# Moving VectorE's output step between the two halves of each batch in three attention loops

## The chip, the core and the metric

The kernel runs as one program on one core of a Trainium2 chip. The metric is the device time of one execution in microseconds, as a median of several executions. Five engines work side by side and meet at semaphores: TensorE (PE) multiplies matrices into PSUM, VectorE (DVE) and ScalarE (ACT) do elementwise work and reductions, GpSimd (POOL) does slower elementwise work, and SyncE (SP) issues transfers. Each engine works through its own instructions in the order in which they are written.

## What is computed

The reference is a decoder of four layers with twelve sub-layers on x of 8 batches, 128 tokens and 128 features, each followed by a residual sum and a layer norm. Three sub-layers are attention with 16 heads of 8 features, and these are what the change touches:

```
# L1_xattn (here "x1"): keys and values from the context, mask over keys
scores = einsum('bhqd,bhkd->bhqk', q, k) / sqrt(8);  scores = where(mask, -1e15, scores)
attn = softmax(scores);  ctx = einsum('bhqk,bhkd->bhqd', attn, v);  return ctx @ Wo + bo
# L2_xattn (here "x2"): the same without a mask
# L2_ffn, first half (here "f2"): self attention with rotary embedding and a causal mask
```

The other sub-layers (mixtures of experts, a quantised feed-forward, recurrences, the first cross attention) run before, between and after these three and are not changed.

## The kernel before

Everything is written out by hand, without a scheduler: each engine has its own program in which the sub-layers follow one another, and semaphores are the only links. Activations lie feature-major in SBUF, with 128 features on the partitions and 1024 tokens along the free axis. What one sub-layer returns is the input of the next.

The three attention sub-layers share one set of functions, called with "x1", "x2" and "f2". Each has a loop over the 8 batches b, and within one batch over v = 0 and 1. One pair (b, v) is a wave, numbered w = 2b + v; it covers 8 of the 16 heads, so a [128 x 1024] block of scores in two PSUM banks. The scores of v = 0 always lie in banks 0 and 1, those of v = 1 in banks 2 and 3, and each v has one SBUF buffer `a_p[:, v]`. The steps of a wave are:

- TensorE `scores(b, v)` (L579 adds a mask in x1 and f2, L582 multiplies). It is issued one batch ahead: wave w + 2 after VectorE's step and ScalarE's exponential of wave w.
- VectorE `maxima(v, w)`: a reduction for the row maxima (L736), then scores minus maxima into `a_p` (L741), which raises `_z`. For w of 2 and more the second one waits until TensorE has turned wave w - 2 and GpSimd has taken its first sum of it.
- ScalarE `exps(v, w)` (L685): the exponential in place, raises `_p`.
- GpSimd (L783, L785, L789): three halving sums of the exponentials.
- TensorE `turn(v, w)` (L590): 8 transposes into banks 4 and 5, after ScalarE has copied the wave before out of them. ScalarE `copies(b, v, w)` (L694) brings them to `a_pt`.

Once per batch come these steps:

- VectorE `inverse(b)` (L748, L749, L750): the last reduction of the sums, a reciprocal, and a copy that repeats it over the features, `a_inv`.
- TensorE `turn_inverse(b)` (L615) transposes `a_inv` into PSUM and raises `_weighed`; ScalarE `spread_inverse(b)` (L690) copies it to `a_rec` and raises `_spread`.
- TensorE `weigh(b)` (L601): the weighted sum of the values, into bank 6 or 7 in turns. It waits for `_oT`, the count of output steps, up to batch b - 2.
- VectorE `outputs(b)` (L760): the weighted sum times the inverse, into `a_oT`. It waits for `_weighed` and `_spread` of its batch. The last batch takes its inverse directly in PSUM (L607, L758).

ScalarE's order inside iteration b is fixed: `exps` of wave 2b + 1, `copies` of wave 2b, `exps` of wave 2b + 2, `copies` of wave 2b + 1, `spread_inverse(b - 1)`. So `spread_inverse(b - 2)` always stands behind `exps` of wave 2b. TensorE's order inside iteration b is: scores of wave 2b + 2, `weigh(b - 1)`, `turn` of wave 2b, scores of wave 2b + 3, `turn` of wave 2b + 1, `turn_inverse(b - 1)`.

In x1 alone VectorE has another job in each iteration, `meanwhile(b)`, a piece of the quantisation of later weights (`four_bits`, L2204 to L2222).

Of the kernel before, what the change touches and what calls it, by code (L numbers as in the profile page):

```python
# [91 lines left out]
def program(nc, xT_in, ctxT_in, ctx_in, mask_in, pack_in, sel8_in, count_in, empty_in, caus_in, identb_in,  # L92
# [5 lines left out]
    with ctx:  # L98
# [417 lines left out]
        def R(t, name):  # L516

            return S(RUN[t][0] + name)

        def waits(eng, t):  # L520

            kind, run = RUN[t]

            def before(name):
                left = LEFT[kind + name]
                return sum(left[0:run]) if isinstance(left, tuple) else run * left
            return lambda name, v: eng.wait_ge(S(kind + name), v + before(name) + CREDIT.get(kind + name, 0))
# [202 lines left out]
        def narrow_vector(dve, t, link, meanwhile=None):  # L730
            wait = waits(dve, t)

            def maxima(v, w):
                wait("_scores", w + 1)
                sc = ps[:, 2 * v:2 * v + 2, :].rearrange("p a (g k) -> p (a g) k", g=4)
                nc.vector.tensor_reduce(a_nmx[:, v], sc, AX.X, ALU.max, negate=True).then_inc(R(t, "_mx"), 1)  # L736
                wait("_mx", w + 1)
                if w >= 2:
                    wait("_turned", w - 1)
                    wait("_added", 3 * w - 5)  # L740
                nc.vector.tensor_tensor(a_p[:, v], sc, a_nmx[:, v].unsqueeze(2).to_broadcast([P, NH // 2, P]),  # L741
                                        ALU.add).then_inc(R(t, "_z"), 1)

            def inverse(b):

                wait("_added", 6 * b + 6)
                wait("_p", 2 * b + 2)
                link(nc.vector.tensor_reduce(a_sum[:, b % 2], a_eighth[:, b % 2], AX.X, ALU.add))  # L748
                link(nc.vector.reciprocal(a_one, a_sum[:, b % 2].rearrange("p v m -> p (v m)")))  # L749
                nc.vector.tensor_copy(a_inv[:, b % 2].rearrange("p (h d) -> p h d", d=HD),  # L750
                                      a_one.unsqueeze(2).to_broadcast([P, NH, HD])).then_inc(R(t, "_rec"), 1)

            def outputs(b):
                wait("_weighed", b + 1)
                if b < B - 1:
                    wait("_spread", b + 1)
                else:
                    nc.vector.reciprocal(a_rec[:, b % 2], ps[:, 6 + b % 2, P:2 * P]).then_inc(R(t, "_rec"), 1)  # L758
                    wait("_rec", b + 1)
                nc.vector.tensor_tensor(a_oT[:, b * P:(b + 1) * P], ps[:, 6 + b % 2, 0:P], a_rec[:, b % 2],  # L760
                                        ALU.mult).then_inc(R(t, "_oT"), 1)

            for b in range(B):
                for v in range(2):
                    if v == 1 and meanwhile:
                        meanwhile(b)
                    maxima(v, 2 * b + v)
                if b > 0:
                    inverse(b - 1)
                if b >= 2:  # L770
                    outputs(b - 2)
            for b in range(B - 2, B):
                outputs(b)

# [1235 lines left out]
        def _(dve):  # L2010
# [188 lines left out]
            def four_bits(b):  # L2199
# [20 lines left out]
                elif b == 7:  # L2220
                    for k, part in enumerate(("k", "v")):
                        V.tensor_tensor(W("l2_w" + part), W("l2_w" + part), r_now[:, k, :], ALU.subtract).then_inc(S("l2_folded"), 1)  # L2222

            narrow_vector(dve, "x1", link, four_bits)
            residual_norm_vector(dve, 4, bo[:, 1:2])

# [135 lines left out]
            residual_norm_vector(dve, 6, meanwhile=scale_weights)  # L2362

            narrow_vector(dve, "x2", link)
            for p in range(2):
                dve.wait_ge(S("norm_rstd"), nth("rms1", p))
# [7 lines left out]

            narrow_rope_vector(dve, "f2", restore_x)
            narrow_vector(dve, "f2", link)
            wait_x(dve, 8)
            for p in range(2):
# [284 lines left out]
```

## Time and profile before

| | us |
|---|---|
| median of 3 runs (942.96 to 948.47) | 943.2 |
| the profiled execution | 942.96 |
| its span in the trace | 941.2 |
| TensorE busy | 871.7 |
| VectorE busy | 669.7 |
| ScalarE busy | 561.4 |
| GpSimd busy | 284.7 |

The profiled execution took 1.76 us beyond its span, and 0.24 us less than the median. Busy shares are averages over sub-layers with different limits: the loops of x1, x2 and f2 lie at about 270 to 331, 416 to 475 and 490 to 549 us of the span, and what limits them is read there. In the rows below, a timeline row gives start, duration, engine, line, operation, what it writes and reads, and in brackets how long its engine sat idle ahead of it and who released it. A window row gives start:end and length, then the busy time and the number of instructions of PE, PEld (TensorE's weight loads), DVE, ACT and POOL, then TensorE's granted clock (1.00 is the full one), the share of the DMA engines and GB/s.

### The profile page before, as it was taken

What the parts mean: (1) busy time and instruction counts of PE and PEld (TensorE: products, weight loads), DVE (VectorE), ACT (ScalarE), POOL (GpSimd) and SP (SyncE); (2) the same over time, 40 slices, a digit from 0 to 9 for tenths busy, and PEclk for the clock granted to TensorE, in tenths of its full rate; (3) what the DMA queues carried; (4) which work ended last, traced back from release to release, by engine and by line L of the source; (5) the groups of instructions that cost most, each with busy time, mean ns of one, the idle gap of its engine ahead of it and who ended that gap; (6) DMA issues with size and microseconds to landing.
All of it is one profiled execution on the core that took longest, in us unless ns stands there. A gap on an engine that the chain in (4) does not pass through costs nothing.

```text
span 941.2 us, 14344 instructions
## 1 busy us (share of the span) xinstructions
PE 871.7 (93%) x4568; PEld 560.2 (60%) x4568; DVE 669.7 (71%) x1167; ACT 561.4 (60%) x984; POOL 284.7 (30%) x283
## 2 busy tenths in 40 slices
PE   8999999999889788989899988999998999999997
PEld 4566645666535543445545544776356888888885
DVE  4666627777779759658859945542357999999996
ACT  5356624555556546456656631332576888888886
POOL 0111013332027400017628607335001433334430
PEclk9999999999999999998999999999999999999999
DMA  9000001111000000000000061402107899999982
GB/s 366 5 1 0 0 1 34 34 33 65 1 1 1 2 0 1 0 1 1 2 1 1 2 246 46 132 23 66 44 1 176 239 233 243 242 240 245 242 222 66
DMA packets 27744, 76.69 MB, mean 81 GB/s; under 512 B 4465, under 2 KB 10865, under 8 KB 27265
## 3 DMA queue, kind: packets, MB, share of 16 engines
q1 hardware_dynamic: 26448, 73.50, 28.3%
q0 software_dynamic: 1248, 2.57, 0.8%
q8 instruction: 29, 0.48, 0.2%
q14 instruction: 19, 0.15, 0.1%
HBM read 72.31 MB, written 5.27 MB: 82 GB/s over the span
## 4 chain that ended last, share of the span: by engine, by line
PE 67%; DVE 18%; ACT 10%; issue 3%; DMA 2%; SPq 0%; DVEq 0%; POOL 0%; ACTq 0%; POOLq 0%
PE ps L796 9%; PE ps L798 9%; PE ps L797 9%; PE ps L1159 4%; PE ps L582 4%; PE ps L590 3%; PE ps L601 3%; DVE arena L741 2%; PE ps L1175 2%; DVE arena L736 2%; ACT arena L685 2%; PE ps L281 2%; PE ps L1437 2%; PE ps L218 2%; DVE parts L830 2%
## 5 line engine op out<-in xcount | busy, mean ns | idle before, releaser
L796 PE MATMUL ps<-parts 128*128 128x512 f32 x416 | 168.9, 406 | 8.4 <-DVE parts L1010 3.4
L798 PE MATMUL ps<-parts 128*128 128x512 f32 x416 | 162.3, 390 | 0.0
L797 PE MATMUL ps<-parts 128*128 128x512 f32 x416 | 162.1, 390 | 0.0
L826 ACT ACTIVATE parts<-ps 128x512 fp32r<-128x512 f32 x192 | 114.8, 598 | 61.8 <-PE ps L798 32.0
L830 DVE TENSOR_TENSOR parts<-ps,parts 128x512 fp32r<-128x512 f32 x192 | 132.5, 690 | 7.0 <-ACT parts L826 0.9
L814 POOL TENSOR_TENSOR parts<-ring,zeros 128x1024 fp32r<-128x1024 f32 (+2 forms) x36 | 50.8, 1420 | 215.5 <-PE ps L798 178.4
L2447 DVE TENSOR_TENSOR ps<-ps,arena 128x512 f32<-128x512 f32 x156 | 108.2, 694 | 4.4 <-DMA arena<-m_comb 3.5
L796 PEld LDWEIGHTS ps<-parts 128*128 128x128 f32 x416 | 78.2, 188 | 37.5 <-DVE parts L830 9.5
L1981 ACT ACTIVATE ps<-ps 128x512 f32<-128x512 f32 x156 | 90.8, 582 | 3.0 <-PE ps L798 0.4
L798 PEld LDWEIGHTS ps<-parts 128*128 128x128 f32 x416 | 78.1, 188 | 16.4
L797 PEld LDWEIGHTS ps<-parts 128*128 128x128 f32 x416 | 78.2, 188 | 15.6 <-issue 0.5
L783 POOL TENSOR_TENSOR arena<-arena 128x512 f32<-128x512 f32 x42 | 53.5, 1273 | 92.4 <-ACT arena L685 92.2
L281 PE MATMUL ps<-zeros 128*128 128x512 bf16 x294 | 73.0, 400 | 3.3 <-ACT arena L1899 1.7
L685 ACT ACTIVATE arena<-arena 128x1024 f32<-128x1024 f32 x48 | 50.8, 1058 | 36.0 <-DVE arena L741 36.0
L736 DVE TENSOR_REDUCE arena<-ps 128x8 f32<-128x1024 f32 x48 | 58.4, 1217 | 11.7 <-PE ps L582 11.5
L694 ACT ACTIVATE arena<-ps 128x1024 f32<-128x1024 f32 x48 | 48.9, 1019 | 27.2 <-PE ps L590 26.6
L819 POOL TENSOR_TENSOR parts<-ring,parts 128x1024 fp32r<-128x1024 f32 (+2 forms) x36 | 63.9, 1783 | 2.2
L741 DVE TENSOR_TENSOR arena<-ps,arena 128x1024 f32<-128x1024 f32 x48 | 58.8, 1225 | 6.0 <-issue 2.0
L590 PEld LDWEIGHTS ps<-pack,arena 128*128 128x128 f32 x384 | 42.9, 145 | 28.7 <-issue 27.5
L582 PE MATMUL ps<-arena 32*128 32x512 f32 x192 | 55.6, 659 | 3.6 <-ACT arena L685 3.6
L590 PE MATMUL ps<-pack,arena 128*128 128x128 f32 x384 | 54.2, 286 | 4.5 <-ACT arena L694 3.6
L281 PEld LDWEIGHTS ps<-zeros 128*128 128x128 bf16 x294 | 29.1, 102 | 44.5 <-issue 17.0
(458 smaller groups left out, 1458.8 us busy)
## 6 DMA issues: line engine op xcount, KB each, us to landing
arena<-m_comb SPq DMA_DIRECT2D x156, 256.0 KB, 4.8
ring<-m_in SPq DMA_DIRECT2D x20, 512.0 KB, 5.5
arena<-m_in SPq DMA_DIRECT2D x4, 1408.0 KB, 10.7
pack<-pack_in SPq DMA_DIRECT2D x1, 2058.5 KB, 9.6
ring<-m_up_in SPq DMA_DIRECT2D x8, 256.0 KB, 2.6
slots_x<-empty_in SPq DMA_DIRECT2D x1, 1491.6 KB, 6.6
pack<-pack_in SPq DMA_DIRECT2D x1, 1186.0 KB, 14.6
pack<-pack_in SPq DMA_DIRECT2D x1, 1149.5 KB, 12.3
```

Source lines behind the costliest of these rows:

```text
L281: nc.tensor.matmul(bank(spare), zeros[:, 0:P], zeros[:, :], start=True, stop=True, skip_group_check=True)
L582: ins = mm(bank(r), a_q[at, b * P:(b + 1) * P], a_kb[at, :, b * P:(b + 1) * P], start=mask is None, stop=True, skip_group_check=True, tile ...
L590: ins = nc.tensor.transpose(ps[:, 4 + n // 4, (n % 4) * P:(n % 4 + 1) * P], a_p[:, v, n, :], ident)
L736: nc.vector.tensor_reduce(a_nmx[:, v], sc, AX.X, ALU.max, negate=True).then_inc(R(t, "_mx"), 1)
L741: nc.vector.tensor_tensor(a_p[:, v], sc, a_nmx[:, v].unsqueeze(2).to_broadcast([P, NH // 2, P]), ALU.add).then_inc(R(t, "_z"), 1)
L796: nc.tensor.matmul(dst, w_high, x_high, start=start, stop=False, skip_group_check=True)
L797: nc.tensor.matmul(dst, w_high, x_low, start=False, stop=False, skip_group_check=True)
L798: return nc.tensor.matmul(dst, w_low, x_high, start=False, stop=stop, skip_group_check=True)
L826: nc.scalar.activation(m_hh[0:rows, p], ps[0:rows, src, :], ACT.Copy).then_inc(R(t, "_hh"), 1)
L830: nc.vector.tensor_tensor(m_hl[0:rows, p], ps[0:rows, src, :], m_hh[0:rows, p], ALU.subtract).then_inc(R(t, "_hl"), 1)
L1981: A_(bank(2 + p) if sent else t_sg[:, p], bank(2 + p), ACT.Silu).then_inc(R("m3", "_silu"), 1)
L2447: V.tensor_tensor(bank(hidden_bank(j, p, lead)), bank(2 + p), half(t_c[:, slot], p), ALU.mult).then_inc(R("m3", "_hid"), 1)
```

## The change

The call of `outputs(b - 2)` moves from the end of iteration b to a place between the two waves of the same iteration, ahead of `meanwhile(b)` and `maxima(1, 2b + 1)`. It concerns b = 2 to 7 in each of the three loops, 18 places in all. `outputs(6)` and `outputs(7)` stay behind the loop. Only VectorE's order changes; no instruction is added or removed, and ScalarE, TensorE, GpSimd and the transfers have the order they had.

```
             for b in range(B):
                 for v in range(2):
-                    if v == 1 and meanwhile:
-                        meanwhile(b)
+                    if v == 1:
+                        if b >= 2:
+                            outputs(b - 2)
+                        if meanwhile:
+                            meanwhile(b)
                     maxima(v, 2 * b + v)
                 if b > 0:
                     inverse(b - 1)
-                if b >= 2:
-                    outputs(b - 2)
             for b in range(B - 2, B):
                 outputs(b)
```

VectorE in x2, one iteration (b = 4) before, from the reduction of wave 8 to `outputs(2)` (`ps` is PSUM; L736 and L741 are `maxima`, L748 to L750 `inverse`, L760 `outputs`; the names in brackets are the semaphores that a row waits for):

```order
L736 TENSOR_REDUCE arena<-ps 128x8 [waits a_scores]
L741 TENSOR_TENSOR arena<-ps,arena 128x1024 [waits a_added,a_turned,a_mx]
L736 TENSOR_REDUCE arena<-ps 128x8 [waits a_scores]
L741 TENSOR_TENSOR arena<-ps,arena 128x1024 [waits a_added,a_turned,a_mx]
L748 TENSOR_REDUCE arena<-arena 128x16 [waits a_p,a_added]
L749 RECIPROCAL arena<-arena 128x16 [waits dve_step]
L750 COPY arena<-arena 128x128 [waits dve_step]
L760 TENSOR_TENSOR arena<-ps,arena 128x128 [waits a_spread,a_weighed]
```

The same iteration after the change:

```order
L736 TENSOR_REDUCE arena<-ps 128x8 [waits a_scores]
L741 TENSOR_TENSOR arena<-ps,arena 128x1024 [waits a_added,a_turned,a_mx]
L760 TENSOR_TENSOR arena<-ps,arena 128x128 [waits a_spread,a_weighed]
L736 TENSOR_REDUCE arena<-ps 128x8 [waits a_scores]
L741 TENSOR_TENSOR arena<-ps,arena 128x1024 [waits a_added,a_turned,a_mx]
L748 TENSOR_REDUCE arena<-arena 128x16 [waits a_p,a_added]
L749 RECIPROCAL arena<-arena 128x16 [waits dve_step]
L750 COPY arena<-arena 128x128 [waits dve_step]
```

The last row before has moved up three places and more: it stands between the two waves, ahead of the reduction of wave 9, and `inverse(3)` now ends the iteration.

VectorE in x1, iteration 5 before, where L2214 is the piece of `four_bits`:

```order
L736 TENSOR_REDUCE arena<-ps 128x8 [waits a_scores]
L741 TENSOR_TENSOR arena<-ps,arena 128x1024 [waits a_added,a_turned,a_mx]
L2214 TENSOR_TENSOR arena<-arena 128x1152
L736 TENSOR_REDUCE arena<-ps 128x8 [waits a_scores]
L741 TENSOR_TENSOR arena<-ps,arena 128x1024 [waits a_added,a_turned,a_mx]
L748 TENSOR_REDUCE arena<-arena 128x16 [waits a_p,a_added]
L749 RECIPROCAL arena<-arena 128x16 [waits dve_step]
L750 COPY arena<-arena 128x128 [waits dve_step]
L760 TENSOR_TENSOR arena<-ps,arena 128x128 [waits a_spread,a_weighed]
```

The same iteration after the change, where the piece of `four_bits` has the line L2215:

```order
L736 TENSOR_REDUCE arena<-ps 128x8 [waits a_scores]
L741 TENSOR_TENSOR arena<-ps,arena 128x1024 [waits a_added,a_turned,a_mx]
L760 TENSOR_TENSOR arena<-ps,arena 128x128 [waits a_spread,a_weighed]
L2215 TENSOR_TENSOR arena<-arena 128x1152
L736 TENSOR_REDUCE arena<-ps 128x8 [waits a_scores]
L741 TENSOR_TENSOR arena<-ps,arena 128x1024 [waits a_added,a_turned,a_mx]
L748 TENSOR_REDUCE arena<-arena 128x16 [waits a_p,a_added]
L749 RECIPROCAL arena<-arena 128x16 [waits dve_step]
L750 COPY arena<-arena 128x128 [waits dve_step]
```

Here the output step stands ahead of the piece of `four_bits` as well.

## Rows read from the trace of the kernel before

**Rows 1.** The page, busy time: engine, us, share, instructions.
```profile
PE 871.7 (93%) x4568; PEld 560.2 (60%) x4568; DVE 669.7 (71%) x1167; ACT 561.4 (60%) x984; POOL 284.7 (30%) x283
```

**Rows 2.** Window totals of the three loops: busy (xcount), clock, DMA share, GB/s.
```profile
285.29:323.95 38.66, 35.01 (x356) 20.21 (x354) 37.73 (x55) 24.15 (x29) 25.24 (x31) 1.00 0.01 1
433.66:466.72 33.06, 29.43 (x329) 18.35 (x330) 32.27 (x47) 24.18 (x29) 24.35 (x30) 1.00 0.01 2
504.45:539.76 35.31, 34.01 (x351) 19.79 (x350) 33.28 (x46) 24.62 (x29) 24.59 (x31) 1.00 0.01 2
```

**Rows 3.** VectorE's timeline in x2, batch 4, and `outputs(6)` at its end: start, duration.
```profile
443.12 1.21 DVE L736 TENSOR_REDUCE arena<-ps 128x8 f32<-128x1024 f32 x1
...
445.50 1.22 DVE L736 TENSOR_REDUCE arena<-ps 128x8 f32<-128x1024 f32 x1
...
448.84 0.28 DVE L760 TENSOR_TENSOR arena<-ps,arena 128x128 f32<-128x128 f32 x1
449.04 1.21 DVE L736 TENSOR_REDUCE arena<-ps 128x8 f32<-128x1024 f32 x1
...
471.10 0.29 DVE L760 TENSOR_TENSOR arena<-ps,arena 128x128 f32<-128x128 f32 x1 [4.29 <-ACT arena L690]
```

**Rows 4.** ScalarE's timeline in x2: batch 4, wave 15, and the last inverses.
```profile
445.62 1.06 ACT L685 ACTIVATE arena<-arena 128x1024 f32<-128x1024 f32 x1 [0.50 <-DVE arena L741]
446.58 1.00 ACT L694 ACTIVATE arena<-ps 128x1024 f32<-128x1024 f32 x1
447.49 0.27 ACT L690 ACTIVATE arena<-ps 128x128 f32<-128x128 f32 x1
448.01 1.06 ACT L685 ACTIVATE arena<-arena 128x1024 f32<-128x1024 f32 x1 [0.26 <-DVE arena L741]
...
465.77 1.06 ACT L685 ACTIVATE arena<-arena 128x1024 f32<-128x1024 f32 x1 [0.26 <-DVE arena L741]
467.54 1.02 ACT L694 ACTIVATE arena<-ps 128x1024 f32<-128x1024 f32 x1 [0.71 <-PE ps L590]
...
470.73 0.27 ACT L690 ACTIVATE arena<-ps 128x128 f32<-128x128 f32 x1
```

**Rows 5.** VectorE's timeline in x1, batch 5, at the piece of `four_bits`.
```profile
305.98 1.61 DVE L2214 TENSOR_TENSOR arena<-arena 128x1152 f32<-128x1152 f32 x1
307.52 1.21 DVE L736 TENSOR_REDUCE arena<-ps 128x8 f32<-128x1024 f32 x1
```

**Rows 6.** ScalarE's timeline in x1: `spread_inverse(3)`.
```profile
307.97 0.27 ACT L690 ACTIVATE arena<-ps 128x128 f32<-128x128 f32 x1
```

**Rows 7.** VectorE's timeline in f2: waves 4 and 14.
```profile
501.51 1.22 DVE L736 TENSOR_REDUCE arena<-ps 128x8 f32<-128x1024 f32 x1
503.22 1.23 DVE L741 TENSOR_TENSOR arena<-ps,arena 128x1024 f32<-128x1024 f32 x1 [0.49 <-DVE arena L736]
...
533.82 1.21 DVE L736 TENSOR_REDUCE arena<-ps 128x8 f32<-128x1024 f32 x1
```

**Rows 8.** TensorE's timeline in x2, batch 4: scores, `weigh`, `turn`.
```profile
446.82 1.13 PE L582 MATMUL ps<-arena 32*128 32x512 f32 x4 [0.38 <-ACT arena L685]
447.88 1.08 PE L601 MATMUL ps<-arena 128*32 128x128 f32 x32
448.89 1.09 PE L590 MATMUL ps<-pack,arena 128*128 128x128 f32 x8
```

**Rows 9.** TensorE's timeline at the start of x2.
```profile
420.32 1.13 PE L582 MATMUL ps<-arena 32*128 32x512 f32 x4 [1.86 <-ACT arena L685]
421.38 1.88 PE L590 MATMUL ps<-pack,arena 128*128 128x128 f32 x8
```

**Rows 10.** Window totals at two falls of the clock, as in rows 2.
```profile
421.50:431.80 10.30, 10.30 (x60) 6.16 (x61) 6.83 (x8) 5.22 (x5) 8.05 (x11) 0.50 0.00 0
365.90:370.30 4.40, 1.80 (x9) 0.97 (x10) 3.50 (x5) 3.06 (x4) 0.00 (x0) 1.00 0.00 0
370.30:373.70 3.40, 3.40 (x10) 1.22 (x8) 3.37 (x4) 2.94 (x3) 0.00 (x0) 0.50 0.00 0
```

## The prediction

> **What bounds the kernel now.** I read the page first, to see that TensorE is busy for 93% of the span [rows 1]; that is an average and says nothing of three short loops. So the second view is the total of each loop by windows [rows 2]. From the first changed place (batch 2) to the last in-loop output step VectorE is busy 37.7 of 38.7 us in x1 and 32.3 of 33.1 us in x2. Nothing that is put on VectorE there is hidden. In f2 it is 33.3 of 35.3 us, and TensorE is busy for 34.0, so these two share the limit. The third view is the timeline of one batch on each engine, since the question is when the operands of `outputs(b - 2)` are there. VectorE in x2 goes from the reduction of wave 8 at 443.12 to that of wave 10 at 449.04 without a listed wait: 5.92 us a batch [rows 3]. A wave takes 2.38 (443.12 to 445.50), so two take 4.76, and the other 1.16 are `inverse` (0.96) and `outputs` (0.20, from 448.84 to the next start).
>
> **When the operands come.** `outputs(2)` needs `spread_inverse(2)` on ScalarE. ScalarE starts the exponential of wave 8 at 445.62, right when VectorE has written that wave, copies wave 7 at 446.58, and only then, at 447.49, starts the 0.27 us copy of the inverse [rows 4]. Its order is fixed and its first step needs VectorE's wave 2b. So the inverse can't be ready when VectorE has just finished wave 2b: exponential, copy and spread must pass first. Before the change VectorE did 3.3 us of other work meanwhile (wave 9 and `inverse(3)`, 445.50 to 448.84) [rows 3].
>
> **The cost of one moved step.** After wave 8, VectorE is free to issue at 445.50. The spread ends at 447.49 + 0.27 = 447.76. The hand-over from ScalarE to VectorE is read from the end of x2, where `outputs(6)` really waits: the spread ends at 470.73 + 0.27 = 471.00 [rows 4] and VectorE starts at 471.10 [rows 3], so 0.10. `outputs(2)` would start at 447.86, and VectorE stands still for 2.36 us. The step itself costs its 0.20 in both kernels. In x1 the same sum for batch 5 is 307.97 + 0.27 + 0.10 - 305.98 = 2.36 [rows 5, 6]: the piece of `four_bits` could have covered it, but stands behind the output step. What is queued behind the waiting step is the whole of wave 2b + 1, and all engines wait for that in turn: exponential, sums, transposes, scores.
>
> **Does the wait shrink in steady state?** Each engine's inputs come at least as early relative to wave 2b, with more time between. A VectorE cycle becomes 5.92 + 2.36 = 8.28 us. ScalarE's work in a batch is 2 x (0.96 + 0.91) + 0.27 = 4.0 us from the starts in [rows 4], GpSimd needs 24 of 33 us now [rows 2], TensorE 29.4 of 33.1. None of them becomes the bound at the full clock. `turn` of wave 7, which the copy needs, ends about 2.6 us after `exps` of wave 7 (scores of 1.06 with or without a mask, transposes of 1.09 [rows 8]), and VectorE finishes wave 8 some 3.3 us after wave 7 (0.96 + 2.38); the exponential of wave 8 adds 0.96 to this margin. So the chain behind wave 2b stays exponential, copy, spread, and the wait stays 2.36 us.
>
> **x2:** 6 x 2.36 = 14.2. One piece comes back at the end. In the old order ScalarE finishes the exponential of wave 15 (start 465.77, next slot 0.96 later, 466.73) and then waits for transposes until 467.54 [rows 4]. These transposes don't depend on wave 15; they run during the last wait instead, which gives back 0.8. x2 comes to 13.4.
>
> **x1:** 14.2 from the same six waits. What returns at the end lies between 0 and the 0.8 of x2. I take 0.1, since the pieces of `four_bits` already give the transposes more time between waves. x1 comes to 14.1.
>
> **f2:** here TensorE carries the mask too, and VectorE is idle for 2.0 us in six batches [rows 2]. From wave 4 at 501.51 to wave 14 at 533.82 five batches take 32.31 us [rows 7]. With VectorE alone setting the pace they take 5 x 8.28 = 41.4, plus the 0.49 that wave 4 waits ahead of the first moved step [rows 7], so 41.9: 9.6 more. The last batch adds 2.36, and a little as the reduction follows later, less what comes back as in x2: 1.8. f2 comes to 11.4.
>
> Together 14.1 + 13.4 + 11.4 = 38.9 us. Added to the profiled execution's 942.96 this is 981.9; the median of the runs lies 0.24 higher, which I leave out. Nothing after the loops hides it, as each sub-layer's input is the output of the one before.
>
> **TensorE's clock.** The waits reach TensorE as gaps. In x2 it starts the scores 1.20 us after the exponential's start and ends the transposes at 448.89 + 1.09 = 449.98 [rows 4, 8]. The next exponential now starts at 448.06 + 2.51 = 450.57, so the next scores at 451.77: a gap of 1.8 us per batch that was none. In x1 it is 1.8 less the mask's matmuls (about 0.46: f2's 34.01 less x2's 29.43 over ten waves [rows 2]) plus the piece of `four_bits` (1.54 in batch 5, from the starts in [rows 5]), so up to 2.9; in f2 it is 1.3. The trace has a case: at the start of x2 TensorE idled 1.86 us before 420.32, and from 421.5 to 431.8 the clock was 0.50, its lower level of 1.2 GHz, the transposes taking 1.88 for eight [rows 9, 10]. Likewise TensorE was busy 1.80 of 4.40 us from 365.9, and the clock was 0.50 over the next 3.4 [rows 10]. So some of the new gaps should be followed by a fall. What a fall costs: the second group of work in a batch (mask 0.46, scores 1.06, transposes 1.09, the inverse's one transpose some 0.2) is 2.8 us at the full level and 5.6 at half. From one exponential's end to the next are 3.3 us, and without the inverse 5.2 have to fit: at most 1.9 us late in x1. Without the mask it is 2.15 and 4.3, at most 1.0 in x2. Bounds: none falls, 0; all twelve gaps of x1 and x2 fall, 6 x 1.9 + 6 x 1.0 = 17.4. The old fall at the start of x2 may go away, since x2 starts at another moment: 10.3 us at half the rate [rows 10] do 5.15 us of work, so this gives back between 0 and 5.2. I take a few falls in x1 at half their bound, some 2 us, as most of a slow stretch lies beside slack. The forecast is **984**.
>
> By the Trainium skill, "TensorE: Matmul & The Clock Gate", section "A second HAM failure mode: psum-queue depth-cycling", short idles between groups of matmuls are enough to make the clock swing between its two levels. The trace has one such fall in a loop, at the start of x2 [rows 9, 10], and no other gap of that size stands in rows 2 to 9. Taken at its word the rule would put the time at the upper figure of the first rival below.
>
> **Rivals.**
> 1. *The clock falls in nearly every batch of x1 and x2.* Mechanism and bound as above: 981.9 + 17.4 = 999.3, with half of it 990.6. For it: the new gaps recur, and most are at least as long as the one of 1.86. Against: TensorE is idle 3.6 us in the loops of x1 and of x2 now, and their clock is 1.00 [rows 2], and slower matmuls shorten the gaps themselves. Chance of over 990: 15%.
> 2. *The wait is shorter than 2.36.* If copy and exponential overlapped more with VectorE's last writes, or waves moved so that only the spread remained (0.27 + 0.10), it would be cheaper; at half the wait, 18 x 1.18 less what returns is about 20 us: 963. Against: three ordered ScalarE steps start after `_z` of wave 2b in every batch. Chance of 950 to 974: 5%.
> 3. *Not slower: the output step frees TensorE.* `weigh(b - 1)` waits for `outputs(b - 3)`, and VectorE's wait falls into room it has. This decides if TensorE, not VectorE, sets the pace and has at least 2.36 us a batch of VectorE idle to spare: then the 18 waits cost nothing, and the time is 943, or a us or two less by earlier `weigh`. For it: f2, where TensorE is busy 34.0 of 35.3 us. Against: VectorE's idle there is 2.0 us over six batches, 0.3 a batch against 2.36 needed, and no more than 0.9 us in all in x1 or x2 [rows 2]. Chance 3%.
> 4. *The change does not do what it says*: the instruction order shows the moved step at every place, and it waits for the two semaphores it did. Below 1%, in the same 3%.
>
> **How the numbers follow.** The forecast's case, 974 to 990, has 77%; rival 1 15%, rival 2 5%, the others 3%. The range of 975 to 995 takes in no falls with the old one gone (981.9 - 5.2 = 976.7) and a small error of the sums, and above it about two thirds of the bound on the falls. A measurement of this kernel tells changes of about 1% from none, 9.4 us: faster by more 1%, within 2%, slower 97%.
>
> **What the profile after would show.** L760 in the loops is released by ScalarE's L690, with 2.3 to 2.5 us idle each, 18 places, some 43 us in all, where before it waited for L690 only three times behind the loops. VectorE's batch in x2 is 8.3 us, in f2 8.3 too. ScalarE's order and durations are unchanged. Wave 15's copy doesn't wait for transposes any more. TensorE has gaps ahead of the scores of odd waves, and the clock shows extra stretches at 0.50 in x1. Wrong would be the forecast if L760 waits clearly under 2 us, if GpSimd or TensorE ends a batch later than ScalarE's spread, or if the clock is at its lower level for most of x1 and x2.

## The result, and the profile after

| | us | ratio to before |
|---|---|---|
| kernel before, median of 4 (942.96 to 948.47) | 945.7 | |
| changed kernel, median of 4 (993.65 to 997.07) | 995.7 | 1.053 (1.048 to 1.057) |
| profiled execution of the changed kernel | 997.4 | span 995.6 |

The change makes the kernel slower by 50 us. A repetition of the changed kernel on another chip gave 992.0 against 948.3, a ratio of 1.046 (1.043 to 1.049). Executions more than 1.5% above the fastest of their kernel are left out of the ratios, but not of the medians and ranges in this text.

The first view is VectorE's list of whom it waited for over the whole changed kernel: us in total, times, longest. The wait of the moved step is at its top.

```profile
DVE arena L760 <- ACT arena L690: 57.7, 21, 3.9
```

Before it was 12.2 us in 3 waits, all behind the loops. Eighteen waits are new. The second view is VectorE's timeline in x1, batches 3 and 4; L2211 and L2213 are pieces of `four_bits`.

```profile
294.12 1.23 DVE L741 TENSOR_TENSOR arena<-ps,arena 128x1024 f32<-128x1024 f32 x1
297.62 0.29 DVE L760 TENSOR_TENSOR arena<-ps,arena 128x128 f32<-128x128 f32 x1 [2.27 <-ACT arena L690]
297.82 1.35 DVE L2211 TENSOR_TENSOR arena<-pack,arena 128x1152 f32<-128x1152 f32 x1
299.21 1.23 DVE L736 TENSOR_REDUCE arena<-ps 128x8 f32<-128x1024 f32 x1
...
303.73 1.23 DVE L741 TENSOR_TENSOR arena<-ps,arena 128x1024 f32<-128x1024 f32 x1
308.75 0.29 DVE L760 TENSOR_TENSOR arena<-ps,arena 128x128 f32<-128x128 f32 x1 [3.80 <-ACT arena L690]
308.96 0.75 DVE L2213 TENSOR_SCALAR arena<-arena 128x1152 f32<-128x1152 f32 x1
```

Against [rows 3], where L760 followed its neighbour without a wait, it now stands 2.27 us behind wave 6 and 3.80 us behind wave 8. ScalarE's timeline shows what lies in these waits.

```profile
295.38 1.06 ACT L685 ACTIVATE arena<-arena 128x1024 f32<-128x1024 f32 x1 [1.30 <-DVE arena L741]
296.34 1.01 ACT L694 ACTIVATE arena<-ps 128x1024 f32<-128x1024 f32 x1
297.25 0.27 ACT L690 ACTIVATE arena<-ps 128x128 f32<-128x128 f32 x1
...
304.99 1.06 ACT L685 ACTIVATE arena<-arena 128x1024 f32<-128x1024 f32 x1 [1.30 <-DVE arena L741]
307.46 1.02 ACT L694 ACTIVATE arena<-ps 128x1024 f32<-128x1024 f32 x1 [1.41 <-PE ps L590]
308.38 0.27 ACT L690 ACTIVATE arena<-ps 128x128 f32<-128x128 f32 x1
```

The short wait is the chain of [rows 4]: exponential, copy, spread, one behind the other. In the long one the copy itself waits 1.41 us for TensorE's transposes. TensorE's timeline at that place:

```profile
299.17 1.09 PE L590 MATMUL ps<-pack,arena 128*128 128x128 f32 x8
302.93 0.59 PE L579 MATMUL ps<-maskb,identb 128*128 128x512 bf16 x2 [2.67 <-ACT arena L685]
303.45 2.08 PE L582 MATMUL ps<-arena 32*128 32x512 f32 x4
305.45 1.97 PE L590 MATMUL ps<-pack,arena 128*128 128x128 f32 x8
```

It stands idle for 2.67 us until the exponential of wave 7, and then its scores take 2.08 us instead of 1.13 and its transposes 1.97 instead of 1.09. The window totals, with the columns of [rows 2], give the clock: the first row is x1 from wave 4 to wave 15, the next three are falls in and at the end of x1, then comes one at the start of x2, and the last row is the whole of x2.

```profile
284.06:339.12 55.06, 45.82 (x364) 25.73 (x360) 36.83 (x52) 24.71 (x30) 29.15 (x33) 0.81 0.00 1
303.50:313.70 10.20, 10.20 (x59) 5.81 (x59) 6.23 (x10) 3.50 (x5) 4.56 (x7) 0.50 0.01 2
324.00:334.20 10.20, 10.20 (x58) 5.64 (x58) 6.16 (x11) 3.65 (x5) 4.76 (x7) 0.50 0.01 2
344.40:351.20 6.80, 5.90 (x71) 4.24 (x70) 1.54 (x3) 1.19 (x2) 0.00 (x0) 0.50 0.01 2
443.40:457.00 13.60, 13.60 (x70) 7.60 (x68) 8.24 (x10) 5.94 (x6) 9.28 (x12) 0.50 0.00 0
439.26:513.91 74.65, 60.30 (x490) 36.22 (x487) 46.63 (x61) 33.59 (x39) 34.27 (x42) 0.76 0.00 1
```

In x1 the clock is 0.81, where it was 1.00 in [rows 2]. For x2 as a whole it is 0.76; the same stretch of the kernel before, with the old fall at its start, has 0.91:

```profile
416.61:472.90 56.29, 48.44 (x489) 29.45 (x486) 45.43 (x60) 33.80 (x39) 34.10 (x42) 0.91 0.01 1
```

The falls shown last 7 to 14 us. Before the change the only one inside the three loops was that of 10.3 us. From the first reduction (L736) of a loop to its last reciprocal (L758) the loops grew as follows, read from the starts in VectorE's timelines:

| us | before | after | growth | forecast without clock |
|---|---|---|---|---|
| x1 | 59.3 | 78.4 | 19.1 | 14.1 |
| x2 | 56.3 | 73.7 | 17.4 | 13.4 |
| f2 | 55.6 | 67.2 | 11.6 | 11.4 |
| outside the three | 770.0 | 776.3 | 6.3 | 0 |

The sum is 54.4 us, the difference of the two spans; the medians differ by 50.0. f2, whose clock fell only once, shows nearly the forecast's number.

### The profile page after: what moved, and what is told of

It is laid out like the page before. It is cut to its first block, busy times and chain, and to the rows that moved or that the text cites. A ratio compares the mean times of both kernels' runs of the same rounds, so it can differ in the third digit from the quotient of the medians.

```text
span 995.6 us, 14324 instructions
## 1 busy us (share of the span) xinstructions
PE 898.6 (90%) x4548; PEld 575.2 (58%) x4568; DVE 667.9 (67%) x1167; ACT 560.8 (56%) x984; POOL 287.0 (29%) x283
## 4 chain that ended last, share of the span: by engine, by line
PE 62%; DVE 20%; ACT 10%; issue 4%; DMA 3%; POOL 1%; SPq 0%; DVEq 0%; another core or an unknown queue 0%; ACTq 0%; POOLq 0%
PE ps L797 8%; PE ps L799 7%; PE ps L798 7%; PE ps L1160 4%; PE ps L582 3%; DVE arena L736 3%; PE ps L590 3%; DVE arena L741 3%; DMA arena<-m_comb 2%; ACT arena L685 2%; PE ps L1176 2%; PE ps L281 2%; PE ps L601 2%; PE ps L1438 2%; PE ps L218 2%
## 5 line engine op out<-in xcount | busy, mean ns | idle before, releaser
L281 PE MATMUL ps<-zeros 128*128 128x512 bf16 x279 | 68.7, 394 | 4.4 <-ACT arena L1900 1.9
L582 PE MATMUL ps<-arena 32*128 32x512 f32 x192 | 63.3, 743 | 9.1 <-ACT arena L685 9.1
L590 PEld LDWEIGHTS ps<-pack,arena 128*128 128x128 f32 x384 | 49.6, 161 | 35.8 <-issue 35.6
L590 PE MATMUL ps<-pack,arena 128*128 128x128 f32 x384 | 62.5, 315 | 7.7 <-ACT arena L694 7.5
L736 DVE TENSOR_REDUCE arena<-ps 128x8 f32<-128x1024 f32 x48 | 58.5, 1218 | 11.6 <-PE ps L582 11.4
L741 DVE TENSOR_TENSOR arena<-ps,arena 128x1024 f32<-128x1024 f32 x48 | 58.8, 1225 | 6.1 <-issue 2.5
## 6 DMA issues: line engine op xcount, KB each, us to landing
pack<-pack_in SPq DMA_DIRECT2D x1, 1186.0 KB, 14.6
pack<-pack_in SPq DMA_DIRECT2D x1, 1149.5 KB, 12.2
```

The lines of the kernel that those rows point to most:

```text
L281: nc.tensor.matmul(bank(spare), zeros[:, 0:P], zeros[:, :], start=True, stop=True, skip_group_check=True)
L582: ins = mm(bank(r), a_q[at, b * P:(b + 1) * P], a_kb[at, :, b * P:(b + 1) * P], start=mask is None, stop=True, skip_group_check=True, tile ...
L590: ins = nc.tensor.transpose(ps[:, 4 + n // 4, (n % 4) * P:(n % 4 + 1) * P], a_p[:, v, n, :], ident)
```

## The experiments

The theory after the result (A): the waits are those of the forecast, about 38 us, and what is above that is TensorE at its lower level, brought on by the gaps that the waits open. The rival (B): the order itself costs more than the forecast said, and the low clock only lies beside it.

**The changed kernel again (after_again)**, without an edit.

> The changed kernel once more, as the control on the same chip as the next three. Before + 48 to 52, with clock falls of 60 us in all more than before.

Measured: 992.0 (988.0 to 992.4), ratio 1.046. That is before + 43.7, less than expected by 4 to 8 us, on a chip whose runs of the kernel before lie between 943.7 and 966.3. The loops in its trace take 78.5, 72.7 and 68.3 us, within 1.2 us of the first one's. Its stretches at the lower level add up to some 76 us, against 28 in the trace of the kernel before, so 48 more and not the expected 60. The falls are not at the same places as in the first trace: f2 has one there and two here.

**Zero matmuls in the gaps (after_fills).** The gap between the transposes of the even wave and the next scores is filled with matmuls of zeros into a part of PSUM that nobody reads.

```
                     turn(v, w)
+                    if v == 0 and b >= 2:
+                        for _ in range({"x1": 14, "x2": 14, "f2": 8}[t]):
+                            mm(ps[:, 6 + (b - 1) % 2, 2 * P:4 * P], zeros[:, 0:P], zeros[:, 0:2 * P], start=True, stop=True, skip_group_check=True)
```

> The changed kernel with zero matmuls of 128x256 on TensorE behind the transposes of the even waves of batches 2 to 7 (14 in x1 and x2, 8 in f2), where TensorE waits for the next exponential. Theory A (the moved step's waits cost about 39 us, and the rest of the 50 us is TensorE at its lower clock level): the clock stays at 1.00 in the loops, every wait of L760 inside the loops is 2.2 to 2.5 us, the loops take 73 (x1), 70 (x2) and 67 us (f2) from first reduction to last reciprocal, and the time is 981 to 986. Theory B (the waits of 3.8 us in x1 and x2 come from the order itself, the low clock is only beside them): the waits stay mixed and the time is 995 or more, since the added matmuls can only delay TensorE.

Measured: 987.1 (982.4 to 994.6), ratio 1.040 (1.035 to 1.046). In x1 every wait in the loop is now 2.27 us except the first (2.44), and waves 4 to 15 take 51.6 us instead of 55.1. But x2 still began with a fall, now of 20 us, in which its first two waits are 3.92 and 3.02, and x1 and f2 ended with one. So the loops took 74.4, 72.7 and 68.4 us instead of 73, 70 and 67, and the time is above what A expected, though well below B's 995. The part on the waits in x1 came out as A said, the sum did not. The trace is of the slowest of the four executions (994.6).

**More of them (after_fills2).**

```
-                        for _ in range({"x1": 14, "x2": 14, "f2": 8}[t]):
+                        for _ in range(26 if b == B - 1 else {"x1": 14, "x2": 14, "f2": 8}[t]):
...
                         if b == 0 and v == 0:
-                            fill(5, 4)
+                            fill({"x1": 7, "x2": 11, "f2": 7}[t], 4)
```

> As after_fills, and also more zero matmuls where falls were left: 26 in batch 7, whose gap is the longest (3.35 us), and 11 instead of 5 at the start of x2. Theory A (the rest above 38 us is the low clock): no fall inside x1, x2 and f2 up to their last reciprocal, the loops' ends take 8.2 to 8.9 us from wave 15, and the time is before + 35 to 39, 981 to 986. Theory B (part of the rest is the order's own, such as longer waits at the ends): it stays at before + 42 or more, although the clock is up.

Measured: 983.6 (976.1 to 992.2), ratio 1.040 (1.035 to 1.044). The window totals of its three loops:

```profile
269.73:343.70 73.97, 63.57 (x618) 38.63 (x618) 53.23 (x71) 33.13 (x39) 37.31 (x42) 1.00 0.01 1
429.77:496.50 66.73, 56.73 (x593) 37.28 (x590) 46.84 (x62) 32.95 (x39) 34.27 (x42) 1.00 0.00 1
512.91:580.70 67.79, 60.26 (x587) 35.36 (x586) 46.61 (x62) 35.23 (x43) 34.32 (x42) 1.00 0.01 1
```

The clock is 1.00 in all three. The same batch as above, x1's batch 4, in VectorE's timeline (the lines stand three lower, as the edit is above them):

```profile
302.01 1.23 DVE L744 TENSOR_TENSOR arena<-ps,arena 128x1024 f32<-128x1024 f32 x1
305.51 0.29 DVE L763 TENSOR_TENSOR arena<-ps,arena 128x128 f32<-128x128 f32 x1 [2.27 <-ACT arena L693]
```

and TensorE's, where the zero matmuls stand in the gap:

```profile
297.45 1.09 PE L590 MATMUL ps<-pack,arena 128*128 128x128 f32 x8
298.38 1.69 PE L645 MATMUL ps<-zeros 128*128 128x256 bf16 x14
301.20 0.59 PE L579 MATMUL ps<-maskb,identb 128*128 128x512 bf16 x2 [1.13 <-ACT arena L688]
301.73 1.13 PE L582 MATMUL ps<-arena 32*128 32x512 f32 x4
302.79 1.09 PE L590 MATMUL ps<-pack,arena 128*128 128x128 f32 x8
```

The wait of 3.80 has become 2.27, though TensorE has more to do. From first reduction to last reciprocal the loops take 73.0, 65.7 and 66.8 us, 13.7 less in sum than those of the changed kernel. This trace is of the fastest of the six executions (976.1, mean clock 0.993); four others lie between 978.0 and 985.5 and one at 992.2, with mean clocks of 0.984 to 0.990, so they spent more time at the lower level than the trace shows; in which parts isn't known. The medians agree in direction (before + 35 against before + 44 on the same chip), but the intervals of the two ratios just overlap (1.0397, 1.035 to 1.044, against 1.0462, 1.043 to 1.049). So the share of the clock is shown by the traces' loops, and its size over all executions isn't settled. B is refuted for the loops: with the clock up, nothing is left in them above the forecast's waits.

**The kernel before without its own fall (before_fills).** [rows 9, 10] show a fall at the start of x2 in the kernel before. The edit is the second one of after_fills2 alone.

> The kernel before with more zero matmuls in batch 0 (7, 11 and 7 in x1, x2 and f2 instead of 5), to keep TensorE from idling 1.86 us at the start of x2. If that idle time brings the clock down for 10 us, the fall goes and waves 0 to 4 of x2 take 9.5 to 10.5 us instead of 12.7: before - 2 to - 3. If the clock falls there for another reason, no change, and the added matmuls cost up to 1 us.

Measured: 944.6 (939.8 to 952.6) against 948.3, ratio 0.997 (0.994 to 1.000). TensorE's timeline at the place of [rows 9]:

```profile
417.60 2.55 PE L281 MATMUL ps<-zeros 128*128 128x512 bf16 x11
420.71 1.13 PE L582 MATMUL ps<-arena 32*128 32x512 f32 x4 [0.57 <-ACT arena L685]
421.77 1.09 PE L590 MATMUL ps<-pack,arena 128*128 128x128 f32 x8
```

The idle time is 0.57 us instead of 1.86, the transposes take 1.09 instead of 1.88, and the fall is gone. Waves 0 to 4 of x2 take 10.9 us instead of 12.7 (the expectation said 10.5 at most), and the whole loop 52.6 instead of 56.3. The window totals of its three loops have the clock at 1.00:

```profile
270.65:330.90 60.25, 52.57 (x522) 29.52 (x522) 53.37 (x71) 33.79 (x39) 34.60 (x42) 1.00 0.01 1
417.00:470.50 53.50, 46.05 (x497) 27.90 (x494) 46.63 (x61) 33.64 (x39) 34.12 (x42) 1.00 0.01 1
486.96:543.50 56.54, 52.07 (x521) 29.29 (x520) 47.46 (x61) 36.22 (x43) 34.29 (x42) 1.00 0.01 2
```

Both orders at full clock can now be set side by side, before_fills and after_fills2: x1 59.3 and 73.0, x2 52.6 and 65.7, f2 55.6 and 66.8. The growths are 13.7, 13.2 and 11.2, in sum 38.1 us. Both traces are of the fastest execution of their kernel; the medians of the two on this chip, 944.6 and 983.6, differ by 39.0.

**One step out of the chain (spread_first).** On ScalarE the inverse is spread ahead of the copy of the odd wave.

```
                     if w + 1 < WAVES:
                         exps(1 - v, w + 1)
+                    if b > 0 and v == 1:
+                        spread_inverse(b - 1)
                     copies(b, v, w)
-                if b > 0:
-                    spread_inverse(b - 1)
```

> The changed kernel with ScalarE's spread_inverse(b - 1) ahead of copies of wave 2b + 1 instead of behind it. Theory A (the wait is the chain exponential, copy, spread): one step of 0.9 us leaves the chain, each wait in the loops falls from 2.27 to 1.3 to 1.5, 18 times, so the time falls by some 16 us, or more with shorter gaps on TensorE: 976 to 982. Rival (the wait is TensorE's turn_inverse, or a fixed cost of the hand-over): the waits stay at 2.2 and the time at 995.

Measured: 977.9 (977.0 to 980.7), ratio 1.032 (1.029 to 1.036), so 14 us less than the changed kernel on the same chip. ScalarE's and VectorE's timelines in x2:

```profile
460.98 1.06 ACT L685 ACTIVATE arena<-arena 128x1024 f32<-128x1024 f32 x1 [1.30 <-DVE arena L741]
461.94 0.26 ACT L690 ACTIVATE arena<-ps 128x128 f32<-128x128 f32 x1
462.10 1.01 ACT L694 ACTIVATE arena<-ps 128x1024 f32<-128x1024 f32 x1
```

```profile
459.72 1.23 DVE L741 TENSOR_TENSOR arena<-ps,arena 128x1024 f32<-128x1024 f32 x1
462.30 0.29 DVE L760 TENSOR_TENSOR arena<-ps,arena 128x128 f32<-128x128 f32 x1 [1.36 <-ACT arena L690]
```

The wait is 2.27 - 0.91 = 1.36, shorter by just the copy's slot. Of the 18 waits in the loops 13 are 1.36, four are 1.48 to 1.72, and one, in a fall of the clock in x1, is 3.07. The rival, a wait of fixed length, is refuted, and the chain is what the forecast took it for.

**One loop alone (x2_only, f2_only).** The step is moved in x2 or in f2 only. This is the edit of x2_only; f2_only has "f2" in both places.

```
-                        if b >= 2:
+                        if b >= 2 and t == "x2":
                             outputs(b - 2)
...
+                if b >= 2 and t != "x2":
+                    outputs(b - 2)
```

> The step is moved in x2 alone, x1 and f2 as in the kernel before. Theory A: six waits of 2.3 us less 0.8 that returns, 13.4, plus up to 4 for the clock: before + 13 to 18, about 961. Theory B (order alone, as the changed kernel's x2 showed): before + 17.4.

> The step is moved in f2 alone. Both theories: before + 11.4 to 11.6, about 957, with the clock at 1.00 in the loop, since TensorE's gap there is only some 1.3 us a batch. If a gap of any size brought the clock down, it would be before + 15.

Measured: x2_only 960.2 (958.2 to 962.6), ratio 1.013 (1.009 to 1.017), before + 12.9; its x2 takes 71.5 us in the trace, 15.2 more. The time lies just below the lower end of A, and its interval (8 to 16 us) leaves out B's 17.4. In this trace x1, where nothing is moved, has a fall at its end as well and takes 60.9 us instead of 59.3, so not every fall comes from a gap that the change opens.

f2_only came to 961.9 with a wide scatter (956.4 to 970.1), ratio 1.018 (1.012 to 1.025), before + 14.6. Its f2 takes 68.3 us in the trace, 12.8 more. The clock fell twice in it, once inside the loop and once at its end:

```profile
538.30:541.30 3.00, 3.00 (x10) 1.50 (x10) 0.67 (x2) 2.05 (x3) 2.26 (x3) 0.50 0.00 0
555.40:558.40 3.00, 2.54 (x48) 2.36 (x52) 0.29 (x1) 0.57 (x2) 0.00 (x0) 0.50 0.00 0
```

So the expected 1.00 in the loop is missed, though the gaps ahead of the first of them are 1.27 us. The median lies near the before + 15 that was named for falls behind gaps of any size; the trace, of the fastest execution, shows only 1.6 us lost in that way, and the scatter leaves the rest open. In the loops' own times both kernels agree with the clean growths of 13.2 and 11.2 plus falls.

**The step behind the piece of four_bits (behind_piece).**

```
                     if v == 1:
+                        if meanwhile:
+                            meanwhile(b)
                         if b >= 2:
                             outputs(b - 2)
-                        if meanwhile:
-                            meanwhile(b)
```

> The changed kernel with the output step behind meanwhile(b) instead of ahead of it, so it differs in x1 alone. Theory A: the pieces of four_bits (0.4, 1.4, 0.8, 1.8, 0.5 and 0.5 us) run inside the wait and shorten it by as much, 5.4 us in all, and TensorE's gaps shrink too: 995.7 becomes 988 to 990. Rival (the clock sets x1's pace, VectorE's waits only fill it): no change, 995.

Measured: 984.3 (980.1 to 988.6), ratio 1.038 (1.033 to 1.042), before + 37. VectorE's timeline in x1, batch 5:

```profile
312.73 1.35 DVE L2215 TENSOR_TENSOR arena<-arena 128x1152 f32<-128x1152 f32 x1
315.09 0.29 DVE L760 TENSOR_TENSOR arena<-ps,arena 128x128 f32<-128x128 f32 x1 [1.01 <-ACT arena L690]
```

1.35 us of the chain are covered and 1.01 left. x1 takes 70.7 us instead of 78.4, so 7.7 less, and the rival is refuted. Its six waits add up to 10.5 us instead of 17.3. How much of that is covered time and how much shorter falls can't be split: the clock still fell twice among these waits, and the one of batch 3 is 1.82 us, although its piece of 1.35 us should have left 0.9. The time is 984 where A expected 988 to 990, but against the kernel before it is 6.7 us less than the repetition's before + 43.7, within the 6 to 8 expected.

**The step between wave and inverse (before_wave_end).** In the kernel before, `outputs(b - 2)` and `inverse(b - 1)` change places.

```
+                if b >= 2:
+                    outputs(b - 2)
                 if b > 0:
                     inverse(b - 1)
-                if b >= 2:
-                    outputs(b - 2)
```

> The kernel before with outputs(b - 2) ahead of inverse(b - 1) at the end of the iteration, so moved up by the three steps of inverse but not ahead of wave 2b + 1. Theory A (the step must stand at least 2.3 us of VectorE's work behind wave 2b): wave 2b + 1 takes 2.4 us and just covers the chain, so the waits are 0 to 0.2 us and the time is that of the kernel before, 946 to 950. Rival (any move ahead of inverse costs, since inverse feeds TensorE): before + 3 or more.

Measured: 945.6 (median of 10, 942.1 to 964.9), ratio 0.998 (0.996 to 1.000), no difference shown. In its x2 the step follows its wave without a wait:

```profile
447.54 1.22 DVE L741 TENSOR_TENSOR arena<-ps,arena 128x1024 f32<-128x1024 f32 x1
448.68 0.28 DVE L760 TENSOR_TENSOR arena<-ps,arena 128x128 f32<-128x128 f32 x1
```

One odd wave of 2.4 us ahead of the step covers the chain. All of the cost lies in crossing that wave.

**A version faster than both (before_fills2).** before_fills with 8 zero matmuls in the gap of batch 7.

> before_fills with 8 more zero matmuls in the gap of batch 7 of each loop. If falls at the loops' ends are part of what makes the runs of the kernel before differ, the median falls by another 1 to 2 us below before_fills (944.6) and the spread narrows; if not, 944 to 946.

Measured: 943.5 (940.9 to 946.7) against 948.3 on the same chip, ratio 0.995 (0.992 to 0.998). It beats the kernel before by 5 us. Its interval overlaps that of before_fills, so what the 8 matmuls add isn't shown; its executions do lie within 5.8 us, where those of before_fills scatter over 12.7.

## Why the prediction was right or wrong

The forecast was 984 in a range of 975 to 995, and the time is 995.7, just above it. The direction and the waits were right, and the term of the clock was too small. Of the 11.7 us between forecast and time 2.7 are the base: 942.96 was the lowest of the four executions, whose median is 945.7. On the repetition's chip the time, 992.0, is inside the range.

- *VectorE bounds the loops, and the step starts 2.36 us late.* Right. The profile lists 2.27 because it counts from the end of L741, while the forecast counted from the moment when VectorE would have begun its next instruction. That moment is earlier, as a row of wave 8 before the change shows beside the 445.50 of [rows 3]:

```profile
444.36 1.22 DVE L741 TENSOR_TENSOR arena<-ps,arena 128x1024 f32<-128x1024 f32 x1
```

  From start to start it was 1.14 us there, and is 3.50 after the change (294.12 to 297.62), so 2.36 more. A batch of x2 became longer by 2.30, not 2.36 (8.22 against 5.92), since the copy of the inverse, followed by another instruction now, takes 0.14 us until the next start instead of 0.22.
- *Each new wait counts in full, less what returns at the ends.* Right: 38.1 us between the two orders at full clock against a sum of 38.9. By loop it was 13.7, 13.2 and 11.2 against 14.1, 13.4 and 11.4. ScalarE's wait for the transposes of wave 14 is gone, as forecast. The 11.6 us by which f2 grew in the changed kernel are these 11.2 and 0.4 of the clock.
- *The waits reach TensorE as gaps, of 1.8 us in x2, up to 2.9 in x1 and 1.3 in f2.* Right: the trace has 1.8 to 2.0, 1.9 to 3.2 and 1.3 to 1.5. (The working names 448.06 and 2.51, where the row has 448.01 and wait and step come to 2.56; the sum is the same.)
- *The clock falls a few times in x1, for some 2 us.* This is the step that failed. In the loops the changed kernel lost 13.7 us to the clock (its trace against that of after_fills2) where the kernel before lost 3.7 (against before_fills), so 10.0 more. By place, the 13.7 are 3.5 between waves 4 and 15 of x1, where the forecast had its 2; 2.4 in waves 0 to 4 of x2 and 3.8 from there to wave 15; 1.9 and 1.7 from wave 15 on in x1 and x2; and 0.4 in f2. So the price of a fall in x1 was right, and the zero for x2 and for the loops' ends was wrong. By medians on one chip the clock's term is smaller: 8.4 us between the changed kernel and after_fills2, less 3.7 between the kernel before and before_fills, leave some 5. They take in executions of both with a lower mean clock than the traced ones.
- Why the term was too small: a wait was lengthened by 1.5 us (3.80 against 2.27), within the bound of 1.9. But the working counted twelve gaps between waves, and left out the longest, in batch 7. There are no more scores to compute there, and TensorE now stands idle for 3.35 us, until ScalarE has made wave 15's exponential and, behind it, the copy of wave 14. Before the change it was 1.21. The first row is from the kernel before, the others from the changed one:

```profile
325.39 1.06 PE L590 MATMUL ps<-pack,arena 128*128 128x128 f32 x8 [1.21 <-ACT arena L694]
...
339.31 1.09 PE L590 MATMUL ps<-pack,arena 128*128 128x128 f32 x8
343.75 1.29 PE L590 MATMUL ps<-pack,arena 128*128 128x128 f32 x8 [3.35 <-ACT arena L694]
346.15 1.94 PE L601 MATMUL ps<-arena 128*32 128x128 f32 x32 [0.90 <-ACT arena L694]
347.85 1.93 PE L607 MATMUL ps<-arena,ones 128*32 128x128 f32 x32
```

  Behind this gap the end of the loop runs at the lower level and has no slack: from wave 15 to the last reciprocal 10.7 us in x1 and 10.5 in x2 instead of the 8.8 of after_fills2. And the old fall at the start of x2, which the forecast saw as a possible gain, stayed and grew from 10.3 to 13.6 us.
- Outside the loops the changed kernel's trace is 6.3 us longer. Of these 1.1 lie between x2 and f2, 18.5 instead of 17.4, where a fall that began in x2 runs on. Another 2.4 lie between x1 and x2, 89.4 instead of 87.0; that they come from the change isn't shown, since before_fills2, with the old order, takes 90.0 there. The other 2.8 lie ahead of x1 and behind f2 and aren't explained.
- *Rival 1, the clock in nearly every batch, 990 to 999.* Its number came true and its condition only in part: the clock was at its lower level for about a third of x1 and half of x2. Its chance was put at 15%. By the rule of the Trainium skill ("TensorE: Matmul & The Clock Gate", section "A second HAM failure mode: psum-queue depth-cycling"), told there of a bf16 kernel, short idles between groups of matmuls make the clock swing. The trace agrees in x2, whose granted clock is 0.76 as a whole, and less so in f2, where it is 0.95 with shorter gaps in every batch.
- *Rival 2, shorter waits, and rival 3, room on VectorE or TensorE.* Neither was seen; no wait in the loops is below 2.27 us, and f2 grew by nearly the forecast's number.

## What to carry to other kernels

A step that only collects a result belongs behind as much other work of its engine as its chain is long. Here 2.4 us of a wave cover a chain of 2.3, and a place ahead of that wave costs the chain in each round. When a wait is added on the engine that sets the pace, look at each gap that it opens on TensorE, also where the loop starts and ends, and price the slower clock with it: in the traces' loops it added 10.0 us to the 38.1 of the waits themselves. Cheap matmuls of zeros in such gaps gave that time back in the traced execution of after_fills2; its other executions were slower, at lower mean clocks.

## What the runs showed of the hardware

A TensorE gap of 1.86 us stood ahead of a fall of 10.3 us at the start of x2 [rows 9, 10], and with 0.57 us in its place there was none. The length of one gap alone doesn't tell whether a fall follows. In the changed kernel's x1 a gap of 1.87 us, up to 293.31, was followed by none and those of 2.67 and 3.16 by one each; in x2 one of 1.80 was followed by none and the next, of 1.79, by one. In f2 the clock fell at 538 us in f2_only and at 576 us in the repetition, with gaps of 1.3 to 1.5 us in each batch. A fall does not end as soon as TensorE is busy: from 303.5 to 313.7 it was busy for all of the 10.2 us, at 0.50. And adding work to TensorE, 14 matmuls of 128x256 that take 1.69 us per batch, shortened the loop around it, x1 by 3.5 us from wave 4 to wave 15.
